# Node stage behind the relations: one-hots made on ScalarE, sums begun at the bias, centring in one operation

## The diff under test

In `nodes2` the one-hots move from VectorE to ScalarE: for each column one activation writes the absolute difference between a lane number and the edge's number into a new buffer, `apart`, and for each half one more activation takes relu(1 - that). ScalarE does this for group i+1 in its iteration i, behind the root of group i-1 and ahead of the square of group i. The sums in `acc` begin at the bias instead of at zero, and GpSimd's addition is dropped. In `Norm`, used once by `nodes0`, twice by `nodes1` and once by `finish`, the mean is no longer made by an operation of its own: the subtraction multiplies the total by -1/48 itself.

```diff
@@ relation_edges, VectorE
-            m.empty(dve)
+            v.tensor_copy(acc[:, :].rearrange("p (w c) -> p w c", c=D), along(c["rb2"][:, :], NW)).then_inc(m.emptied, 1)
@@ nodes2
+        apart, parted = s.sb("apart", [P, HALF, P]), s.sem("parted")
...
-        @block.gpsimd
-        def _(pool):
-            for g in range(NGW):
-                hold(pool, added, 2 * g + 2, pool_passed)
-                nc.gpsimd.tensor_tensor(group(g), group(g), along(c["rb2"][:, :], GW), ALU.add).then_inc(shifted, 1)
@@ nodes2, VectorE
-            def mark(g):
-                for h in (2 * g, 2 * g + 1):
-                    wait(dve, summed, h - 1)
-                    v.tensor_tensor(hot[h % 2][:, :, :], spread(order.rest[:, h * HALF:(h + 1) * HALF], P),
-                                    along(c["lane"][:, :], HALF), ALU.is_equal).then_inc(hot_ready, 1)
-
             def join(g):
                 dve.wait_ge(x_loaded[g % 2], 16 * (g // 2 + 1))
-                dve.wait_ge(shifted, g + 1)
+                dve.wait_ge(added, 2 * g + 2)
...
             dve.wait_ge(dinv_ready, 1)
-            mark(0)
             for i in range(NGW + 2):
                 if 2 <= i:
                     vary(i - 2)
                 if i < NGW:
                     add(i)
-                if i + 1 < NGW:
-                    mark(i + 1)
                 if 2 <= i:
                     result(i - 2)
                 if 1 <= i <= NGW:
                     join(i - 1)
@@ nodes2, ScalarE
+            def mark(h):
+
+                wait(act, summed, h - 1)
+                for i in range(HALF):
+                    w = h * HALF + i
+                    last = nc.scalar.activation(apart[:, i, :], c["lane"][:, :], ACT.Abs, bias=order.rest[:, w:w + 1],
+                                                scale=-1.0)
+                last.then_inc(parted, 1)
+                act.wait_ge(parted, h + 1)
+                nc.scalar.activation(hot[h % 2][:, :, :], apart[:, :, :], ACT.Relu, bias=1.0, scale=-1.0).then_inc(
+                    hot_ready, 1)
+                act.wait_ge(hot_ready, h + 1)
+
+            mark(0)
+            mark(1)
             act.wait_ge(dm_ready, 1)
             nc.scalar.activation(dinv[:, :], dinv[:, :], ACT.Sqrt).then_inc(deg_rooted, 1)
             for i in range(NGW + 1):
                 if i >= 1:
                     g = i - 1
                     act.wait_ge(varied, 2 * g + 2)
                     nc.scalar.activation(root[:, :], var[:, :], ACT.Sqrt).then_inc(rooted, 1)
+                if i + 1 < NGW:
+                    mark(2 * i + 2)
+                    mark(2 * i + 3)
                 if i < NGW:
                     act.wait_ge(centred, i + 1)
                     nc.scalar.activation(square[:, :, :], group(i), ACT.Square).then_inc(squared, 1)
@@ Norm.centre
-        st = Steps(dve, self.averaged, 2, 2 * u + b)
+        st = Steps(dve, self.averaged, 1, 2 * u + b)
         st.did(v.tensor_reduce(self.total[R, :], x, AX, ALU.add))
         st.wait()
-        st.did(v.tensor_scalar(self.mean[R, :], self.total[R, :], 1.0 / D, None, ALU.mult))
-        st.wait()
-        v.tensor_tensor(self.centred[b][R, :, :], x, spread(self.mean[R, :], D), ALU.subtract).then_inc(
-            self.centred_ready, 1)
+        v.scalar_tensor_tensor(self.centred[b][R, :, :], spread(self.total[R, :], D), -1.0 / D, x, ALU.mult,
+                               ALU.add).then_inc(self.centred_ready, 1)
```

More of the change, by code:

```diff
@@ L1302, in nodes2 @@
                                                                            "dinv_ready"))
-        hot_ready, summed, added, shifted, joined, totalled, centred, squared, varied, rooted, inverted = (
-            s.sem(n) for n in ("hot_ready", "summed", "added", "shifted", "joined", "totalled", "centred", "squared",
+        hot_ready, summed, added, joined, totalled, centred, squared, varied, rooted, inverted = (
+            s.sem(n) for n in ("hot_ready", "summed", "added", "joined", "totalled", "centred", "squared",
                                "varied", "rooted", "inverted"))
-        normed, built, pool_passed = s.sem("normed"), s.sem("built"), s.sem("pool_passed")
+        normed, built = s.sem("normed"), s.sem("built")
         block = ctx.enter_context(nc.Block())
@@ L1842, in __init__ @@
         self.nc = nc
-        self.total, self.mean, self.spread, self.var, self.root, self.inv = (
-            s.sb(f"{tag}_{n}", [P, GN]) for n in ("total", "mean", "spread", "var", "root", "inv"))
+        self.total, self.spread, self.var, self.root, self.inv = (
+            s.sb(f"{tag}_{n}", [P, GN]) for n in ("total", "spread", "var", "root", "inv"))
         self.centred = [s.sb(f"{tag}_centred{b}", [P, GN, D]) for b in range(2)]
```

## What the kernel has to compute

```python
def _L2_gnn_ref(inputs, norm, weight1, weight2, bias1, bias2, src, dst, rel_type):
    ...
    msg = h2[src, rel_type] * norm
    agg = jax.ops.segment_sum(msg, dst, num_segments=inputs.shape[0])
    return jax.nn.relu(agg + bias2)
x = _layernorm(x + _L2_gnn_ref(x, edge_weight1, ...), axis=-1)   # eps 1e-5, no gamma or beta
```

## Baseline

| | |
|---|---|
| time, median of 3 runs | 5816.22 us (5808.65 to 5820.94) |
| the profiled execution's own time | 5818.16 us |
| its span | 5816.4 us |
| busy over the span | PE 54%, PEld 42%, DVE 60%, ACT 14%, POOL 52% |
| `nodes2`, window 4514 to 4812 us | DVE 263.46 us, PE 173.72 us, POOL 62.98 us, ACT 25.42 us busy; granted PE clock 0.50 |

### Its profile

The page is one execution under the profiler, slowest core; times in us unless marked ns, Lnnn a source line. Parts: engine busy times, 40 slices in busy tenths (PEclk is TensorE's granted clock), DMA queues, the critical chain, the costliest instruction groups (busy, mean ns, idle before and its releaser), DMA issues. The chain is left out here.

```text
span 5816.4 us, 55182 instructions
## 1 busy us (share of the span) xinstructions
PE 3123.3 (54%) x15699; PEld 2449.2 (42%) x15699; DVE 3511.1 (60%) x7882; ACT 843.1 (14%) x1679; POOL 3026.7 (52%) x2514
## 2 busy tenths in 40 slices
PE   1954452666556666666661006666666553666710
PEld 1622220666545555545440004444444553666710
DVE  7666665444486444554445996666666894444389
ACT  1210000000021111111110113333333000000211
POOL 0577502777525888888784227772000226777215
PEclk9976655555555555555555558888888555555555
DMA  0000003222123323332322321110000221111203
GB/s 21 2 2 2 2 0 141 63 64 61 40 90 79 46 31 46 46 46 33 43 22 82 115 79 20 20 20 8 1 1 1 80 100 33 19 19 18 68 24 109
DMA packets 202149, 246.80 MB, mean 42 GB/s; under 512 B 121680, under 2 KB 158702, under 8 KB 201894
## 3 DMA queue, kind: packets, MB, share of 16 engines
q0 software_dynamic: 119248, 49.78, 8.7%
q1 hardware_dynamic: 52982, 115.32, 6.4%
q10 hardware_dynamic: 29664, 78.69, 3.5%
HBM read 154.02 MB, written 89.48 MB: 42 GB/s over the span
## 5 line engine op out<-in xcount | busy, mean ns | idle before, releaser
L885 POOL DMA_INDIRECT gcn_rows<-tmp_table,keep_take x391 | 429.0, 1097 | 417.3 <-DMA tmp_sum1b<-keep_zeros 298.5
L1251 PE MATMUL psum<-keep_identb,rel_parts 128*105 128x128 bf16 x1564 | 142.0, 243 | 750.6 <-DVE rel_parts L1166 419.2
L517 POOL DMA_INDIRECT tmp_sorted<-sort_pay,sort_row x391 | 380.6, 973 | 263.4 <-DVE sort_row L604 144.4
L1489 POOL DMA_INDIRECT flt_rows<-tmp_table,flt_take x400 | 417.8, 1044 | 156.6 <-issue 120.6
L885 POOL DMA_INDIRECT last_rows<-tmp_table,keep_take x391 | 426.7, 1091 | 138.9 <-issue 118.8
L885 POOL DMA_INDIRECT l_rows<-tmp_table,keep_take x391 | 381.0, 974 | 165.3 <-issue 118.8
L1327 POOL TENSOR_TENSOR l_acc<-l_acc,keep_rb 128x672 f32<-128x672 f32 x28 | 63.0, 2249 | 767.7 <-DVE l_acc L1355 767.7
L1251 PEld LDWEIGHTS psum<-keep_identb,rel_parts 128*105 128x105 bf16 x1564 | 126.0, 147 | 796.5 <-issue 785.0
L1704 DVE TENSOR_TENSOR flt_hot_d<-flt_rows,keep_zline 128x595 f32<-128x595 f32 (+1 forms) x80 | 62.3, 779 | 594.5 <-DMA flt_rows<-tmp_table,flt_take 594.5
L1505 POOL DMA_INDIRECT tmp_sum1b<-flt_total,flt_put x200 | 319.6, 1598 | 72.0 <-issue 41.0
L1505 POOL DMA_INDIRECT tmp_sum1a<-flt_total,flt_put x200 | 319.9, 1599 | 69.2 <-issue 36.7
(11 more groups left out here) (309 smaller groups left out, 9075.9 us busy)
## 6 DMA issues: line engine op xcount, KB each, us to landing
flt_line<-in_src_line SPq DMA_DIRECT2D x75, 320.0 KB, 5.1
tmp_sum1a<-keep_zeros ACTq DMA_DIRECT2D x40, 245.0 KB
tmp_sum1b<-keep_zeros ACTq DMA_DIRECT2D x40, 245.0 KB
tmp_table<-n_row ACTq DMA_DIRECT2D x14, 700.0 KB, 3.3
n_x<-tmp_table SPq DMA_DIRECT2D x14, 700.0 KB
tmp_table<-sort_cnt ACTq DMA_DIRECT2D x14, 686.0 KB, 6.5
n_sa<-tmp_sum1a SPq DMA_DIRECT2D x14, 686.0 KB
n_sb<-tmp_sum1b SPq DMA_DIRECT2D x14, 686.0 KB
```

Source lines behind the costliest of these rows:

```text
L517: nc.gpsimd.indirect_dma_start(out=d["sorted"], in_=pay[:, t, :], in_offset=None, out_offset=bass.IndirectOffsetOnAxis(ap=row[:, t:t + 1], ...
L885: self.nc.gpsimd.indirect_dma_start(out=self.msgs[:, j * self.W:(j + 1) * self.W], out_offset=None, in_=table, in_offset=bass.IndirectOffs ...
L1251: last = t.transpose(view[:, at:at + P], parts[i][k % DEEP][:, q, 0:KS], c["identb"][:, :])
L1489: self.nc.gpsimd.indirect_dma_start(out=into[k][0:rows, t, 0:self.width], out_offset=None, in_=self.table, in_offset=bass.IndirectOffsetOn ...
```

## Measured

Slower: a run takes 2.5% more time than it did.

The changed kernel takes 5960.76 us, median of 4 runs (5955.79 to 5966.42), against 5815.43 us for the kernel before: ratio 1.0251, 95% interval 1.0233 to 1.0269. It is 145 us slower. The profiled execution spans 5954.1 us.

What follows compares the result with a forecast made beforehand. The prediction took one chain through the engines, 16.5 us a group against VectorE's 10.6, to bound the node stage: 5816 + 159 (loop) + 8 (start) - 12 (centring) + 3 (bias) gave 5974 us, range 5925 to 6010.

Steps and rivals of the forecast that it cites:

- VectorE alone set the old period, 10.6 us: Node stage before the change: VectorE, busy nearly throughout, sets 10.6 us a group; its one-hots, a group ahead, hide TensorE's 6.2 us.
- one chain of 16.5 us: Node stage loop after the change: marks 6.1, matmuls 3.1, addition, VectorE passes 5.2, square, root and handovers follow one another, 16.5 us.
- An absolute difference of 128 elements takes 0.30 us: ScalarE's one-hots: estimated 0.30 us each from 0.85 ns an element and 0.19 us fixed, 14 of them a group.
- 27 groups at 5.9 us more are 159 us: Node stage loop: 16.5 us against 10.6 a group adds 159 us over 27 groups.
- The start costs 8 us: Start of the node stage: the first marks on ScalarE delay the root of the degrees, adding some 8 us.
- The shorter centring gives 12 us: `Norm`: an operation of 0.53 us goes 42 times, also in the last stage; most is moved port waiting, 12 us back.
- Starting from the bias adds 3 us: Sums in `acc` beginning at the bias instead of zero: about 3 us more, mostly hidden.
- The way to the other side: Node stage: ScalarE's marks run ahead, VectorE alone remains at 7.1 us a group, about 5706 us; faster by over 0.2%: chance 0.04.
- 298 us for the node stage: Length the prediction gave the node stage in the kernel before: about 298 us.

## Afterwards

### Why the prediction was right, and which of its terms missed

The prediction was 5974 us with a range of 5925 to 6010; 5961 was measured. **The main cause of the slowdown is the order in which ScalarE makes the one-hots, with a lead of one group, so that they stand on a closed chain through all three engines; this lengthened the node stage's period from 10.6 to 16.8 us.** It is shown by the run that changes the lead and leaves the work: with four one-hot buffers and a lead of two groups the same activations gave 5744 us, faster than the kernel before (5821 in the same runs), at a period of 8.3 us. A wait for buffers was not the cause: in the changed kernel the one-hot activations waited only once, 13.4 us ahead of the stage.

- *VectorE alone set the old period, 10.6 us, and made the one-hots a group ahead, so that the matmuls were hidden.* This held. With the one-hots back on VectorE and GpSimd's bias addition gone, the period was 9.2 us and the kernel took 5771 us.
- *The new order puts one-hots, half of the matmuls, addition, scaling, joining, square, variance and root in one chain of 16.5 us.* This held, and it measured 16.8. Between root and second addition the trace has 6.3 us of one-hots and 3.4 us until the second half's products are there, where the sum had 6.1 and 3.1; the rest of the chain took 7.1 us, where the sum had 7.3. The stress on the root was too strong: with the one-hots put ahead of it the period was still 15.7 us and the kernel took 5937 us. The lead, not the root, closes the chain.
- *An absolute difference of 128 elements takes 0.30 us.* The estimate came from activations without a bias per partition. One record of the new kind lasts 0.386 us, longer than estimated. But seven in a row last 2.15 us, so they start (2.15 - 0.386) / 6 = 0.294 us apart. The estimate missed both the longer record and the overlap, and by luck the two errors cancel in the spacing, which is what the chain pays; at 0.386 us each the sum would have been an estimated 14 x 27 x 0.086 = 33 us higher, close to the end of the range. The Trainium skill, ScalarE: Activation LUTs, section What ACT_TABLE_LOAD costs, gives about 280 ns + 0.833 ns an element with a bias read by pointer, and an overlap of about 93 ns for activations in a row. For 128 elements that is an estimated 387 ns a record and 294 ns of spacing, and the trace agrees with both. The same page of the Trainium skill, section Table sets: the hidden batching unit, says that relu and abs are in every set: the number of table loads is 5 in both traces, so none was added.
- *27 groups at 5.9 us more are 159 us.* Between first and last square it is 161.9 us: about 26 rounds at 6.2 us more, and one short round at the end that is alike in both kernels.
- *The start costs 8 us.* This is the term that failed, in sign. The stage's beginning, from the last one-hots of the relation stage to ScalarE's first square, became 8.4 us shorter (27.6 in place of 36.0). The root of the degrees does wait for the first one-hots, until 4505.3, and the reciprocal behind it starts 14.9 us after the relation stage's last one-hots, 3.4 later than the 11.5 of before. But VectorE was through with it at 4508.5, when the products of the first group were there or about to come; the first addition followed the relation stage's last one-hots by 17.5 us, where it had been 18.6. And VectorE, which had made two more groups of one-hots at 3.5 us each ahead of its first join, went straight on: from first addition to first square 10.1 us, where it had been 17.4. The other runs agree: the beginning took 27.5 and 27.6 us in the two other kernels with one-hots on ScalarE, and 34.4 us with the one-hots back on VectorE. I had priced the operation that was delayed, and neither who waits for it nor what leaves the same stretch. The two profiled spans differ by 137.7 us, where the sum had 158: this term is 16.4 us of that, the loop came out 2.9 above its term, and everything else 7 below, about as much as kernels with the same code differ by ahead of this stage (4491.0 to 4498.7 at the relation stage's last one-hots).
- *The shorter centring gives 12 us, because most of what it removes is waiting.* Alone it gave 12 us, with an interval of 8 to 18, out of 42 us of busy time removed. In the last stage 20.2 us of means went and 14.5 came back in the centring. The waits follow GpSimd: in the kernel before, one of the means ran from 5697.35 to 5699.05, and the GpSimd multiplication beside it ended at 5699.02; and two one-hot operations took 2.09 us in place of 3.50 once GpSimd's addition was gone. The Trainium skill, SBUF — State Buffer, section SBUF: two separate sides, describes a port pair that VectorE and GpSimd lock against each other for a whole instruction; the lengthened operations agree with that, though no run here separates the port from other reasons.
- *Starting from the bias adds 3 us, mostly hidden.* No run shows this term. The broadcast copy takes 10.0 us where the clearing took 15.7, so the operation itself became shorter. From the last centring of the second node stage to the first one-hots of the relation stage, where it lies, the kernel before took 68.1 us and the four kernels that start from the bias 68.9 to 72.1, the one with the centring alone 69.5: no gain of 5.7 us appears. No run here isolates it.
- *The way to the other side: ScalarE's one-hots run ahead, and VectorE alone remains with 7.1 us a group, 5706 us in all.* In the order of the change they did not run ahead. In the order that lets them, the period fell to 8.3 us, not to 7.1, as ScalarE's own operations fill 7.2 us of the round and it waits 1.1 us for the variance. The time was 5744 us.

The prediction's 298 us for the node stage come from a window that ends too early: from its first one-hots at 4516.2 to its last store at 4823.3 it is 307 us. No term of the sum rests on that.

### What to carry to other kernels

When work moves to an engine that already takes part in a loop, write down for one round what each of its instructions waits for and who waits for it next; an engine busy for 42% (169.7 of 400 us) can set the period when its work stands between two waits. A producer needs a lead that covers its own time and that of what follows it: here a lead of one group more turned a loss of 145 us into a gain of about 76. With a lead can go buffers; the run with the longer lead had two more of a half, and whether they were needed is not shown. Price an operation that is taken out on an engine that shares with another by what the same stretch gives back, not by its busy time.

### What the runs showed of the hardware

- Seven activations of 128 elements with a bias per partition last 2.15 us together, 0.294 us apart, while each record lasts 0.386 us: they overlap. Multiplying records by their mean (392 x 0.387 = 152 us) overstates the engine's busy time of 120.1 us for them.
- In the profile a memory fill of 128x18816 float32 on VectorE lasted 15.7 us, and a copy of a 48-element row spread over the same tile 10.0 us.
- Small operations beside GpSimd stretch by much more than their size: the mean of 128x28 elements took 0.18 us at best and 1.70 us at worst in the last stage.
